# New orders of the attention stage's work on TensorE, VectorE, ScalarE and GpSimd

## The chip, the cores and the metric

The kernel runs on one core of a Trainium2 chip, in one launch. The metric is device time in microseconds: the median of several runs. Three runs of the kernel before gave 2009.73 us (2008.56 to 2012.47).

## The reference, cut to what matters

A one-layer vision tower on 64 images of 196 patches, width 192: a tokenizer (one matrix per patch position), attention without softmax, and a mixture of eight experts. All is fp32. The change touches the attention stage only:

```python
def attn(x, Wq, Wk, Wv, Wg, Wo, gn_weight, gn_bias):   # x: layer norm of h, (64, 196, 192)
    Q = xpos((x @ Wq).reshape(B, T, 6, 128), +1.0)      # rotary with decay
    K = xpos((x @ Wk).reshape(B, T, 6, 128), -1.0)
    V = (x @ Wv).reshape(B, T, 6, 64)
    scores = einsum('bihd,bjhd->bhij', Q, K) * 128 ** -0.5 * decay_mask(T)   # causal
    out = einsum('bhij,bjhv->bihv', scores, V)
    normed = group_norm(out)                            # per image and head, over T and 64
    return (normed * silu(x @ Wg)) @ Wo
h = h + attn(layernorm(h), ...)
h = h + ffn(layernorm(h), ...)   # routing: softmax, argmax, rank within the expert, capacity
```

## The kernel before, in words

The work goes through three stages: tokenize, attend, experts. `attend` takes the 64 images as 32 pairs. Each engine has its own program, a list of steps per pair written out by hand in a function `pair`, and the engines meet at semaphores. Pairs 0 to 3 are written out, pairs 4 to 31 are 14 rounds of a loop of two pairs (on each engine, `Fori(2, PAIRS // 2)`), and three further lists drain the pipeline. The pipeline is four pairs deep: while pair p is projected and scored (`now`), the last head pair of p-1 is finished, its group norm taken and its outputs gated (`gated`), p-2 is projected out and added to the residual (`added`), and the tokens of p-3 are routed and dispatched (`routed`).

Queries and keys of two heads (a head pair) are two *units*; a pair has six, n = 0 to 5. A unit is projected by TensorE (`project`) into one of two PSUM double banks `pj` as 128-row parts (L668, `wide`) and 64-row parts (L676, `narrow`), since 192 = 128 + 64. ScalarE copies it with halves exchanged (`swap`, L865), VectorE multiplies the unit itself by the cosine (`straighten`, L1041), GpSimd multiplies the copy by the sine (`turn`, L955) and adds the two (`rotate`, L963). `swapped` has two buffers. The next user of a bank waits for VectorE's or ScalarE's read of it. Values and gates go through the same two banks (`values`, `gates`; copied by L887, L900 and L1062).

Scores of a head pair and image (`scores`, L738, 64-row parts) go into the one `s_bank`; VectorE masks them (`decay`, L1051), and `outputs` (L752) multiplies them with the values into `o_bank`, which ScalarE copies (L873). From two statistics (L1068, L1075) and a small matmul (`group_statistics`) VectorE gets the group norm: variances, an inverse root in a seed and three steps of three instructions (L1096 to L1103), and the scale (`scale_groupnorm`, L1113 to L1115). ScalarE normalizes with it (L906, six instructions), VectorE gates (`gate_outputs`, L1121), and TensorE projects out (`project_out`, L772), which VectorE adds to the residual (L1133).

Routing: `shift_logits` (L1148 to L1151) and `choose_experts` (L1157 to L1159) on VectorE, a prefix sum on TensorE, `place_tokens` (L1182 to L1184), then four indirect DMAs that GpSimd issues (`dispatch`, L970). `add_residual` waits until rows dispatched two pairs earlier have landed.

Of the kernel before, what the change touches and what calls it, by code (L numbers as in the profile page):

```python
# [19 lines left out]
H = 6  # L20
# [482 lines left out]
def attend(nc, a, h_dram, z_dram, xT, prob, count, groups):  # L503
    with ExitStack() as ctx:
# [60 lines left out]
        QK_SLOT, G_SLOT = (0, 1, 0, 1, 1, 0), (0, 1)  # L565
# [96 lines left out]
        def _(pe):  # L662
# [21 lines left out]
            def project(p, par, n, wide_first):  # L684

                bank = pj[QK_SLOT[n]]
                if n == 0:
                    if later(p):
                        pe.wait_ge(qk_straight, p * 6)
                elif n == 1:  # L690
                    if later(p):
                        pe.wait_ge(g_gated, p * 2)
                elif n < 4:
                    pe.wait_ge(qk_straight, p * 6 + (n - 1))
                elif n == 4:
                    pe.wait_ge(v_copied, p * 2 + 2)
                else:
                    pe.wait_ge(g_gated, p * 2 + 1)
# [5 lines left out]
            def values(p, par, i, wide_first):  # L704

                bank = pj[i]
                pe.wait_ge(qk_straight, p * 6 + (3 + i))
# [5 lines left out]
            def gates(p, par, part, wide_first):  # L713

                bank = pj[G_SLOT[part]]
                if part == 0:
                    pe.wait_ge(v_copied, p * 2 + 1)
                else:
                    pe.wait_ge(qk_straight, p * 6 + 5)
# [22 lines left out]
            def outputs(p, hp):  # L742
# [3 lines left out]
                elif later(p):  # L746
                    pe.wait_ge(stats_read, p)
# [55 lines left out]
            def pair(r, par):  # L803
# [9 lines left out]
                if added:  # L813
                    project_out(p - 2, par, 0)
                if gated:
                    scores(p - 1, 1 - par, 2, 1)
                if now:
                    project(p, par, 2, False)
                if gated:
                    outputs(p - 1, 2)  # L820
                if added:
                    project_out(p - 2, par, 1)
                if now:
                    project(p, par, 3, True)
                    scores(p, par, 0, 0)
# [3 lines left out]
                    values(p, par, 0, False)  # L829
                if routed:  # L830
                    prefix(p - 3)
                if gated:
                    group_statistics(p - 1)
                if now:
                    values(p, par, 1, True)
                    scores(p, par, 0, 1)
                    gates(p, par, 0, False)
                    project(p, par, 4, True)
# [4 lines left out]
                    gates(p, par, 1, True)  # L843
# [14 lines left out]
        def _(act):  # L858
# [22 lines left out]
            def copy_values(p, i):  # L881
# [5 lines left out]
                act.activation(v[:, i], pj[i][:, :, 0:H * DV + E], ACT.Copy).then_inc(v_copied, 1)  # L887
# [22 lines left out]
            def pair(r, par):  # L910
                p = r * 2 + par
                now, gated, added, routed = live(p), live(p - 1), live(p - 2), live(p - 3)
                if now:
                    swap(p, 0)
                    swap(p, 1)
                if gated:
                    copy_outputs(p - 1, 1 - par, 2)
                if now:
                    swap(p, 2)
                if routed:  # L920
                    exponentiate(p - 3, 1 - par)
                if now:
                    swap(p, 3)
                    copy_values(p, 0)
                    copy_values(p, 1)
                    half_tanh(p, par, 0)
                    swap(p, 4)
                    swap(p, 5)
                    copy_outputs(p, par, 0)
                if gated:  # L930
                    normalize_outputs(p - 1, 1 - par, 0)
                if now:
                    half_tanh(p, par, 1)
                if gated:
# [16 lines left out]
        def _(pool):  # L951
# [28 lines left out]
            def pair(r, par):  # L980
# [6 lines left out]
                if now:  # L987
                    turn(p, 1)
                    rotate(p, par, 0)
                    rotate(p, par, 1)  # L990
                    turn(p, 2)
                    rotate(p, par, 2)
                    turn(p, 3)
                    rotate(p, par, 3)
                if routed:
                    dispatch(p - 3, 1 - par)
                if now:
# [3 lines left out]
                    rotate(p, par, 5)  # L1001

# [13 lines left out]
        def _(dve):  # L1016
# [169 lines left out]
            def pair(r, par):  # L1186
                p = r * 2 + par
                now, gated, added, routed = live(p), live(p - 1), live(p - 2), live(p - 3)
                if gated:
                    decay(p - 1, 2, 0)  # L1190
                if routed:
                    shift_logits(p - 3, 1 - par)
                if now:
                    straighten(p, par, 0)
                if added:
                    add_residual(p - 2, par, 0)
                if gated:
                    output_statistics(p - 1, 1 - par, 1)
                    decay(p - 1, 2, 1)
                if now:  # L1200
                    straighten(p, par, 1)
                if routed:
                    choose_experts(p - 3)
                if gated:
                    output_statistics(p - 1, 1 - par, 2).then_inc(stats_taken, 1)
# [617 lines left out]
```

## Time and profile before

| | |
|---|---|
| profiled execution | 2007.67 us, span 2005.6 us |
| attention stage | about 264 to 1480 us |
| TensorE busy over the span | 1836.5 us (92%) |
| VectorE | 1412.6 us (70%) |
| ScalarE | 749.2 us (37%) |
| GpSimd | 1014.8 us (51%) |
| mean granted TensorE clock | 0.946 |

Times are microseconds from the start of the span. PE is TensorE, DVE VectorE, ACT ScalarE, POOL GpSimd. A busy TensorE isn't one at its peak: matmuls overlap, so what one step takes is read from the starts of neighbouring steps.

### The profile page before, as it was taken

The numbers are of one execution on the slowest core, as the hardware profiler recorded it, in microseconds if no ns is written. First come the engines' busy times: TensorE is split into PE (matmuls) and PEld (weight loads), VectorE is DVE, ScalarE is ACT, GpSimd is POOL, SyncE is SP. The second block draws the span as 40 slices with busy tenths as digits, with TensorE's granted clock in tenths as the row PEclk, the third lists the DMA queues.
The fourth block names the chain that finished last, engine by engine and source line by source line (L and its number), as shares of the span: only waits on it lengthen the run. The fifth ranks groups of instructions, "written<-read, shape, count | busy, mean of one in ns | idle before, by whom it ended". The sixth has DMA issues, their size and how long they took to land. (4 is left out here: it accounts for less than half of the span.)

```text
span 2005.6 us, 41743 instructions
## 1 busy us (share of the span) xinstructions
PE 1836.5 (92%) x12324; PEld 1276.9 (64%) x12324; DVE 1412.6 (70%) x4191; ACT 749.2 (37%) x1800; POOL 1014.8 (51%) x709
## 2 busy tenths in 40 slices
PE   5778879999999999999999999999729999999997
PEld 2344446666666666666666666666518888888886
DVE  6888825777777777687786787777736767665654
ACT  4666623333333323323333333333214434444443
POOL 0000037677776777777777777677522222344343
PEclk8776679999999999999999999999959999999999
DMA  8999740000000100000000001000046555576662
GB/s 345 384 364 362 290 131 17 27 30 27 27 29 27 35 21 30 32 27 27 29 26 27 29 26 32 24 29 25 19 129 206 180 197 168 184 250 218 205 220 72
DMA packets 135263, 226.91 MB, mean 113 GB/s; under 512 B 35454, under 2 KB 103815, under 8 KB 135022
## 3 DMA queue, kind: packets, MB, share of 16 engines
q1 hardware_dynamic: 118862, 203.90, 29.8%
q0 software_dynamic: 14928, 20.88, 3.1%
q10 hardware_dynamic: 1360, 1.00, 0.2%
q14 instruction: 89, 0.73, 0.1%
q8 instruction: 24, 0.39, 0.1%
HBM read 180.53 MB, written 37.28 MB: 109 GB/s over the span
## 5 line engine op out<-in xcount | busy, mean ns | idle before, releaser
L955 POOL TENSOR_TENSOR att_swapped<-att_swapped,att_sin_t 128x784 f32<-128x784 f32 x192 | 355.6, 1852 | 416.5 <-ACT att_swapped L865 415.7
L963 POOL TENSOR_TENSOR att_rot<-att_rot,att_swapped 128x784 f32<-128x784 f32 x192 | 355.7, 1853 | 96.4 <-DVE att_rot L1041 91.0
L668 PE MATMUL pj<-att_x,att_wqk 128*128 128x392 f32 x768 | 298.8, 512 | 10.0 <-DMA att_sin_t<-in_c_sin 10.0
L865 ACT ACTIVATE att_swapped<-pj 128x784 f32<-128x784 f32 x192 | 158.0, 823 | 373.3 <-PE pj L676 295.6
L1722 POOL DMA_INDIRECT out<-ffn_y,ffn_token x112 | 115.0, 1027 | 280.3 <-DVE ffn_y L1468 255.1
L738 PEld LDWEIGHTS s_bank<-att_rot 64*128 64x128 f32 (+1 forms) x3072 | 211.4, 162 | 60.2 <-issue 11.2
L1051 DVE TENSOR_TENSOR att_sm<-s_bank,att_mask 128x528 f32<-128x528 f32 x192 | 135.7, 707 | 155.8 <-PE s_bank L738 113.1
L1693 ACT ACTIVATE ffn_hid<-ffn_h,ffn_b 128x256 f32<-128x256 f32 x336 | 134.9, 474 | 281.2 <-PE ffn_h L1605 279.8
L1618 PE MATMUL ffn_o<-ffn_w,ffn_hid 128*128 128x192 f32 x1344 | 229.2, 327 | 0.0
L1618 PEld LDWEIGHTS ffn_o<-ffn_w,ffn_hid 128*128 128x128 f32 x1344 | 217.0, 190 | 0.6 <-issue 0.3
L738 PE MATMUL s_bank<-att_rot 64*128 64x196 f32 (+1 forms) x3072 | 211.1, 276 | 5.5 <-POOL att_rot L963 5.5
L1041 DVE TENSOR_TENSOR att_rot<-pj,att_cos_t 128x784 f32<-128x784 f32 x192 | 186.2, 970 | 41.6 <-ACT att_swapped L865 35.8
L668 PEld LDWEIGHTS pj<-att_x,att_wqk 128*128 128x128 f32 x768 | 135.1, 190 | 114.6 <-issue 36.4
L676 PE MATMUL pj<-att_x,att_wqk 64*128 64x392 f32 x768 | 176.1, 536 | 16.8 <-DVE att_rot L1041 16.8
L970 POOL DMA_INDIRECT dispatched<-att_row,att_slot_i x128 | 135.2, 1056 | 108.1 <-DVE att_slot_i L1184 76.0
L424 PE MATMUL tok<-tok_patches,tok_mix 128*64 128x192 f32 x784 | 124.7, 459 | 44.3 <-DVE tok_mix L368 41.4
L1601 PE MATMUL ffn_h<-ffn_xfT,ffn_w 128*128 128x256 f32 x672 | 158.5, 386 | 0.8 <-ACT ffn_xfT L1684 0.8
L772 PE MATMUL m_bank<-att_wo,att_cc 128*128 128x200 f32 (+1 forms) x768 | 146.0, 340 | 11.2 <-DVE att_cc L1121 10.3
L772 PEld LDWEIGHTS m_bank<-att_wo,att_cc 128*128 128x128 f32 (+1 forms) x768 | 118.7, 167 | 32.3 <-DVE att_cc L1121 10.6
L1601 PEld LDWEIGHTS ffn_h<-ffn_xfT,ffn_w 128*128 128x128 f32 x672 | 127.4, 194 | 16.7 <-issue 1.4
L368 DVE SCALAR_TENSOR_TENSOR tok_mix<-tok_patches,tok_mwb,tok_mix 128x128 f32<-128x128 f32 x392 | 120.1, 348 | 21.1 <-ACT tok_mix L297 4.3
L873 ACT ACTIVATE att_cc<-o_bank 128x392 f32<-128x392 f32 x96 | 47.2, 491 | 198.5 <-PE o_bank L752 198.5
(167 smaller groups left out, 2751.9 us busy)
## 6 DMA issues: line engine op xcount, KB each, us to landing
tok_patches<-in_patches SPq DMA_DIRECT2D x98, 768.0 KB, 6.3
ffn_w<-in_w SPq DMA_DIRECT2D x112, 576.0 KB
att_x<-xT SPq DMA_DIRECT2D x32, 392.0 KB, 2.8
ffn_rows<-dispatched SPq DMA_DIRECT2D x56, 196.0 KB, 2.8
h_rows<-tok_hs SPq DMA_DIRECT2D x98, 96.5 KB, 5.6
att_hres<-h_rows SPq DMA_DIRECT2D x32, 193.0 KB
ffn_b<-in_b SPq DMA_DIRECT2D x56, 96.0 KB
ffn_fix_rows<-dispatched SPq DMA_DIRECT2D x24, 196.0 KB
```

Source lines behind the costliest of these rows:

```text
L668: ins = pe.matmul(out(side), lhs(side, slice(0, 128), 1 - side, side), rhs(side, slice(0, 128), 1 - side, side), start=first, stop=not first)
L676: ins = pe.matmul(out(side), lhs(side, at, side, 2), rhs(side, at, side, 2), start=first, stop=not first)
L738: ins = pe.matmul(s_bank[0:keys.stop - keys.start, j, t * N:t * N + N - keys.start], k[:, keys], q[:, keys.start:N], start=(part == 0), st ...
L772: ins = pe.matmul(m_bank[0:rows.stop - rows.start, t * (E + D):(t + 1) * (E + D)], cc[:, par, m, i, rows], wo[:, m], start=(m == 0), stop= ...
L865: act.activation(swapped[:, n % 2].rearrange("p t i n -> p t (i n)"), pj[QK_SLOT[n]][:, ::-1, 0:2 * N], ACT.Copy).then_inc(qk_swapped, 1)
L955: pool.tensor_tensor(swapped[:, n % 2], swapped[:, n % 2], sin_t[:, n % 2].unsqueeze(2).broadcast_to([128, 2, 2, N]), ALU.mult).then_inc(q ...
L963: pool.tensor_tensor(dst, dst, swapped[:, n % 2], ALU.add).then_inc(qk_rotated, 1)
L970: pool.indirect_dma_start(z_dram, bass.IndirectOffsetOnAxis(ap=slot_i[0:n, par, t:t + 1], axis=0), row[0:n, par, t, E:], None).then_inc(ro ...
L1041: dve.tensor_tensor(rot[:, head_slot(par, n // 2), n % 2], pj[QK_SLOT[n]][:, :, 0:2 * N].rearrange("p t (i n) -> p t i n", i=2), cos_t[:, ...
L1051: dve.tensor_tensor(sm[:, i], s_bank[:, :, 0:WIDE], mask[:, 2 * hp:2 * hp + 2], ALU.mult).then_inc(s_decayed, 1)
L1601: pe.matmul(h_out(m), w1[:, s, m * 128:(m + 1) * 128], xfT[:, s, 1 - m % 2], start=(m < 4), stop=False, skip_group_check=True)
L1618: ins = pe.matmul(o_bank[s % 2][:, t * D:(t + 1) * D], hid[:, s, m, t * 128:(t + 1) * 128], w2[:, s, m], start=(m == 0), stop=(m == FM - 1))
```

## The change

The same instructions are issued on every engine, except that some semaphores waited for are others. What moves:

- TensorE: unit 2 is projected ahead of the second scores of p-1, unit 3 ahead of the second output projection; values stand among units 3, 4 and 5, both in bank 0, the gates both in bank 1; the order of 128-row and 64-row parts inside a projection is another, so that scores stand between 64-row parts; the last outputs of p-1 come later.
- ScalarE: all of units 0 to 3 are copied first; the normalization stands behind the second gates' tanh.
- GpSimd: each turn is followed by its rotation where it can be; the dispatch is last in the list.
- VectorE: the logits and the choice of experts come first in the list, ahead of unit 0. The steps of the inverse root are spread between decays; the scale of the group norm comes behind unit 5; the slots and the gating are last.

The diff, without the parts that only follow from it:

```diff
@@ -562,7 +562,7 @@
-QK_SLOT, G_SLOT = (0, 1, 0, 1, 1, 0), (0, 1)
+QK_SLOT, V_SLOT, G_SLOT = (0, 1, 0, 1, 1, 0), (0, 0), (1, 1)
...
@@ -690,12 +690,14 @@
         elif n == 1:
             if later(p):
                 pe.wait_ge(g_gated, p * 2)
-        elif n < 4:
-            pe.wait_ge(qk_straight, p * 6 + (n - 1))
+        elif n == 2:
+            pe.wait_ge(qk_straight, p * 6 + 1)
+        elif n == 3:
+            pe.wait_ge(qk_straight, p * 6 + 2)
         elif n == 4:
+            pe.wait_ge(qk_straight, p * 6 + 4)
+        elif n == 5:
             pe.wait_ge(v_copied, p * 2 + 2)
-        else:
-            pe.wait_ge(g_gated, p * 2 + 1)
...
@@ -703,8 +705,11 @@

     def values(p, par, i, wide_first):

-        bank = pj[i]
-        pe.wait_ge(qk_straight, p * 6 + (3 + i))
+        bank = pj[V_SLOT[i]]
+        if i == 0:
+            pe.wait_ge(qk_straight, p * 6 + 3)
+        else:
+            pe.wait_ge(v_copied, p * 2 + 1)
...
@@ -714,9 +719,9 @@

         bank = pj[G_SLOT[part]]
         if part == 0:
-            pe.wait_ge(v_copied, p * 2 + 1)
+            pe.wait_ge(qk_straight, p * 6 + 5)
         else:
-            pe.wait_ge(qk_straight, p * 6 + 5)
+            pe.wait_ge(g_gated, p * 2 + 1)
...
@@ -743,8 +748,10 @@
         pe.wait_ge(s_decayed, p * 6 + (2 * hp + 2))
         if hp:
             pe.wait_ge(o_copied, p * 3 + hp)
-        elif later(p):
-            pe.wait_ge(stats_read, p)
+        else:
+            pe.wait_ge(v_copied, p * 2 + 2)
+            if later(p):
+                pe.wait_ge(stats_read, p)
...
@@ -812,35 +819,37 @@
             project(p, par, 1, False)
         if added:
             project_out(p - 2, par, 0)
+        if now:
+            project(p, par, 2, True)
         if gated:
             scores(p - 1, 1 - par, 2, 1)
         if now:
-            project(p, par, 2, False)
-        if gated:
-            outputs(p - 1, 2)
+            project(p, par, 3, False)
         if added:
             project_out(p - 2, par, 1)
         if now:
-            project(p, par, 3, True)
-            scores(p, par, 0, 0)
             if not later(p):
                 pe.wait_ge(weights_in, ALL_IN)
                 fold_switch()
-            values(p, par, 0, False)
+            values(p, par, 0, True)
+            scores(p, par, 0, 0)
+        if gated:
+            outputs(p - 1, 2)
+        if now:
+            project(p, par, 4, True)
+            scores(p, par, 0, 1)
+            values(p, par, 1, False)
+        if gated:
+            group_statistics(p - 1)
         if routed:
             prefix(p - 3)
-        if gated:
-            group_statistics(p - 1)
-        if now:
-            values(p, par, 1, True)
-            scores(p, par, 0, 1)
-            gates(p, par, 0, False)
-            project(p, par, 4, True)
+        if now:
+            gates(p, par, 0, True)
             scores(p, par, 1, 0)
             outputs(p, 0)
             project(p, par, 5, True)
             scores(p, par, 1, 1)
-            gates(p, par, 1, True)
+            gates(p, par, 1, False)
             outputs(p, 1)

     pe.wait_ge(ones_made, 1)
@@ -913,25 +922,22 @@
         if now:
             swap(p, 0)
             swap(p, 1)
+            swap(p, 2)
+            swap(p, 3)
         if gated:
             copy_outputs(p - 1, 1 - par, 2)
-        if now:
-            swap(p, 2)
         if routed:
             exponentiate(p - 3, 1 - par)
         if now:
-            swap(p, 3)
             copy_values(p, 0)
+            swap(p, 4)
             copy_values(p, 1)
             half_tanh(p, par, 0)
-            swap(p, 4)
+            copy_outputs(p, par, 0)
             swap(p, 5)
-            copy_outputs(p, par, 0)
+            half_tanh(p, par, 1)
         if gated:
             normalize_outputs(p - 1, 1 - par, 0)
-        if now:
-            half_tanh(p, par, 1)
-        if gated:
             normalize_outputs(p - 1, 1 - par, 1)
         if now:
             copy_outputs(p, par, 1)
@@ -985,20 +991,19 @@
         if gated:
             scale_logits(r - 1 + par, p - 1, 1 - par)
         if now:
+            rotate(p, par, 0)
             turn(p, 1)
-            rotate(p, par, 0)
             rotate(p, par, 1)
             turn(p, 2)
+            turn(p, 3)
             rotate(p, par, 2)
-            turn(p, 3)
             rotate(p, par, 3)
-        if routed:
-            dispatch(p - 3, 1 - par)
-        if now:
             turn(p, 4)
             rotate(p, par, 4)
             turn(p, 5)
             rotate(p, par, 5)
+        if routed:
+            dispatch(p - 3, 1 - par)

     pool.wait_ge(qk_weights_in, QK_IN)
     for r in range(2):
@@ -1186,72 +1191,72 @@
     def pair(r, par):
         p = r * 2 + par
         now, gated, added, routed = live(p), live(p - 1), live(p - 2), live(p - 3)
+        if routed:
+            shift_logits(p - 3, 1 - par)
+            choose_experts(p - 3)
+        if now:
+            straighten(p, par, 0)
         if gated:
             decay(p - 1, 2, 0)
-        if routed:
-            shift_logits(p - 3, 1 - par)
-        if now:
-            straighten(p, par, 0)
+        if now:
+            straighten(p, par, 1)
         if added:
             add_residual(p - 2, par, 0)
         if gated:
+            decay(p - 1, 2, 1)
+        if now:
+            straighten(p, par, 2)
+        if gated:
             output_statistics(p - 1, 1 - par, 1)
-            decay(p - 1, 2, 1)
-        if now:
-            straighten(p, par, 1)
-        if routed:
-            choose_experts(p - 3)
-        if gated:
-            output_statistics(p - 1, 1 - par, 2).then_inc(stats_taken, 1)
-            aggregate(p - 1)
         if added:
             add_residual(p - 2, par, 1)
-        if now:
-            straighten(p, par, 2)
-        if gated:
-            square_means()
-        if routed:
-            weigh_tokens(p - 3, 1 - par)
-        if added:
             row_statistics(p - 2, par)
         if now:
             straighten(p, par, 3)
-        if routed:
-            read_prefix(p - 3)
-        if now:
             if not later(p):
                 keep_switch()
             decay(p, 0, 0)
         if gated:
+            output_statistics(p - 1, 1 - par, 2).then_inc(stats_taken, 1)
+            aggregate(p - 1)
+            square_means()
+        if now:
+            straighten(p, par, 4)
+        if routed:
+            weigh_tokens(p - 3, 1 - par)
+        if now:
+            decay(p, 0, 1)
+        if gated:
             read_group_statistics(p - 1)
         if added:
             read_row_variances(p - 2, par)
+        if gated or added:
+            rsqrt_seed()
+        if now:
+            gates(p, par, 0)
+        if gated or added:
+            rsqrt_step()
+        if now:
+            decay(p, 1, 0)
+        if routed:
+            read_prefix(p - 3)
+        if gated or added:
+            rsqrt_step()
+            rsqrt_step()
+        if now:
+            decay(p, 1, 1)
+            straighten(p, par, 5)
+        if gated:
+            scale_groupnorm(p - 1)
+        if now:
+            gates(p, par, 1)
+            output_statistics(p, par, 0)
         if routed:
             place_tokens(p - 3, 1 - par)
-        if now:
-            decay(p, 0, 1)
-        if gated or added:
-            rsqrt_seed()
-            rsqrt_step()
-            rsqrt_step()
-            rsqrt_step()
-        if now:
-            gates(p, par, 0)
-        if gated:
-            scale_groupnorm(p - 1)
-        if now:
-            straighten(p, par, 4)
-            decay(p, 1, 0)
         if added:
             scale_rows(p - 2, par)
-        if now:
-            decay(p, 1, 1)
-            straighten(p, par, 5)
-            gates(p, par, 1)
         if gated:
             gate_outputs(p - 1, 1 - par)
-        if now:
-            output_statistics(p, par, 0)

     for r in range(2):
         for par in range(2):
```

## Rows read from the trace of the kernel before

**Rows 1.** Stretch; its us; busy us of PE, PEld, DVE, ACT, POOL; clock; DMA; GB/s.
```profile
300.00:1400.00 1100.00, 1065.88 (x7721) 691.31 (x7718) 821.09 (x2150) 357.48 (x656) 792.67 (x505) 1.00 0.09 27
```

**Rows 2.** Waits, TensorE, 300 to 1400 us: total, times, longest.
```profile
PE pj L676 <- DVE att_rot L1041: 16.8, 12, 1.4
PE pj L668 <- DVE att_rot L1041: 15.1, 28, 0.6
```

**Rows 3.** Timeline of VectorE, two pairs: start, us, instruction, [idle before <-releaser].
```profile
810.82 1.67 DVE L1121 SCALAR_TENSOR_TENSOR att_cc<-att_cc,att_gate 128x1176 f32<-128x1176 f32 x1 [0.76 <-ACT att_cc L906]
...
833.10 0.17 DVE L1184 CAST att_slot_i<-att_slot 128x4 uint32<-128x4 f32 x1
...
838.13 0.18 DVE L1114 TENSOR_TENSOR att_gb<-att_gm,att_ga 128x6 f32<-128x6 f32 x1
...
846.84 1.66 DVE L1121 SCALAR_TENSOR_TENSOR att_cc<-att_cc,att_gate 128x1176 f32<-128x1176 f32 x1 [0.75 <-ACT att_cc L906]
...
852.05 0.71 DVE L1051 TENSOR_TENSOR att_sm<-s_bank,att_mask 128x528 f32<-128x528 f32 x1 [3.02 <-issue]
852.68 1.54 DVE L1148 TENSOR_TENSOR att_logits<-att_row,att_ny 128x32 f32<-128x32 f32 x1
...
854.90 0.97 DVE L1041 TENSOR_TENSOR att_rot<-pj,att_cos_t 128x784 f32<-128x784 f32 x1
...
858.73 1.70 DVE L1159 TENSOR_TENSOR att_chosen<-att_pick,att_route 128x32 bf16<-128x32 f32 x1
...
884.45 1.67 DVE L1121 SCALAR_TENSOR_TENSOR att_cc<-att_cc,att_gate 128x1176 f32<-128x1176 f32 x1 [0.76 <-ACT att_cc L906]
```

**Rows 4.** Timeline of GpSimd, the same two pairs.
```profile
834.10 1.01 POOL L970 DMA_INDIRECT dispatched<-att_row,att_slot_i  x1 [1.71 <-DVE att_slot_i L1184]
...
839.25 1.87 POOL L955 TENSOR_TENSOR att_swapped<-att_swapped,att_sin_t 128x784 f32<-128x784 f32 x1
841.21 1.84 POOL L963 TENSOR_TENSOR att_rot<-att_rot,att_swapped 128x784 f32<-128x784 f32 x1
...
852.33 1.84 POOL L955 TENSOR_TENSOR att_swapped<-att_swapped,att_sin_t 128x784 f32<-128x784 f32 x1 [1.00 <-ACT att_swapped L865]
```

**Rows 5.** Timeline of TensorE, the same two pairs.
```profile
817.34 1.18 PE L738 MATMUL s_bank<-att_rot 64*128 64x196 f32 x16
818.35 0.88 PE L676 MATMUL pj<-att_x,att_wqk 64*128 64x392 f32 x4
...
826.04 1.07 PE L738 MATMUL s_bank<-att_rot 64*128 64x196 f32 x16
826.95 0.87 PE L676 MATMUL pj<-att_wv,att_x 64*128 64x392 f32 x4
...
842.36 1.07 PE L738 MATMUL s_bank<-att_rot 64*128 64x196 f32 x16
...
851.23 2.19 PE L772 MATMUL m_bank<-att_wo,att_cc 128*128 128x200 f32 x12
853.35 1.18 PE L738 MATMUL s_bank<-att_rot 64*128 64x196 f32 x16
855.93 0.93 PE L676 MATMUL pj<-att_x,att_wqk 64*128 64x392 f32 x4 [1.40 <-DVE att_rot L1041]
```

**Rows 6.** Timeline of ScalarE: copy of unit 5, first three normalizations.
```profile
842.57 0.82 ACT L865 ACTIVATE att_swapped<-pj 128x784 f32<-128x784 f32 x1 [3.52 <-PE pj L676]
...
843.67 1.42 ACT L906 ACTIVATE att_cc<-att_cc,att_gb,att_ga 128x196 f32<-128x196 f32 x3
```

**Rows 7.** Longest waits of TensorE in timelines; clock after the second.
```profile
1071.38 1.18 PE L738 MATMUL s_bank<-att_rot 64*128 64x196 f32 x16 [2.23 <-POOL att_rot L963]
...
1457.81 4.37 PE L772 MATMUL m_bank<-att_wo,att_cc 128*128 128x200 f32 x12 [10.28 <-DVE att_cc L1121]
...
1457.50:1462.50 5.00, 4.37 (x12) 3.25 (x12) 1.11 (x6) 0.42 (x3) 0.00 (x0) 0.50 0.03 9
```

**Rows 8.** DMA issues, 400 to 1300 us: KB where known, us to landing.
```profile
dispatched<-att_row,att_slot_i POOLq DMA_INDIRECT x96, 2.7
```

More of the change, by code:

```diff
@@ L886, in copy_values @@
                     act.wait_ge(z_scaled, p)
-                act.activation(v[:, i], pj[i][:, :, 0:H * DV + E], ACT.Copy).then_inc(v_copied, 1)
+                act.activation(v[:, i], pj[V_SLOT[i]][:, :, 0:H * DV + E], ACT.Copy).then_inc(v_copied, 1)
             def half_tanh(p, par, part):
@@ L1197, in pair @@
                 if gated:
-                    output_statistics(p - 1, 1 - par, 1)
                     decay(p - 1, 2, 1)
-                if now:
-                    straighten(p, par, 1)
-                if routed:
-                    choose_experts(p - 3)
-                if gated:
-                    output_statistics(p - 1, 1 - par, 2).then_inc(stats_taken, 1)
-                    aggregate(p - 1)
-                if added:
-                    add_residual(p - 2, par, 1)
                 if now:
@@ L1211, in pair @@
                 if gated:
-                    square_means()
-                if routed:
-                    weigh_tokens(p - 3, 1 - par)
+                    output_statistics(p - 1, 1 - par, 1)
                 if added:
+                    add_residual(p - 2, par, 1)
                     row_statistics(p - 2, par)
@@ L1228, in pair @@
                     read_row_variances(p - 2, par)
-                if routed:
-                    place_tokens(p - 3, 1 - par)
-                if now:
-                    decay(p, 0, 1)
                 if gated or added:
                     rsqrt_seed()
+                if now:
+                    gates(p, par, 0)
+                if gated or added:
                     rsqrt_step()
+                if now:
[3 more added lines that the diff above has]
+                if gated or added:
                     rsqrt_step()
@@ L1242, in pair @@
                 if now:
-                    straighten(p, par, 4)
-                    decay(p, 1, 0)
+                    gates(p, par, 1)
+                    output_statistics(p, par, 0)
+                if routed:
+                    place_tokens(p - 3, 1 - par)
                 if added:
                     scale_rows(p - 2, par)
-                if now:
-                    decay(p, 1, 1)
-                    straighten(p, par, 5)
-                    gates(p, par, 1)
                 if gated:
                     gate_outputs(p - 1, 1 - par)
-                if now:
-                    output_statistics(p, par, 0)
             for r in range(2):
```

## The prediction

> **What bounds the kernel now.** I read the busy shares by stretch first, then the waits of TensorE, then its timeline over two pairs, then what VectorE and GpSimd did at the waits. The attention stage (300 to 1400 us) has TensorE busy 97% at granted clock 1.00, VectorE 75%, GpSimd 72%, ScalarE 32% [rows 1]. TensorE's idle time there is 34 us, nearly all of it in two waits for a unit that VectorE straightens [rows 2]: 28 times 0.54 us, and 12 times 1.40 us. The second belongs to every other pair. From one gating of outputs (L1121) to the next takes 36.02 us, then 37.61 us [rows 3]; the long one follows the end of a loop round. There VectorE waits 3.02 us for nothing that the profile names, 5.21 us from the start of L1121 (846.84) to the next instruction that isn't of the round before (852.05). The next one, L1148, takes 1.54 us though it handles 32 elements per partition, since it ends when GpSimd's turn ends (852.68 + 1.54 = 854.22; 852.33 + 1.84 = 854.17) [rows 3, 4]. L1159, as small, takes 1.70 us. So VectorE instructions with two operands in SBUF wait for a GpSimd product that is under way. They don't wait for a dispatch: L1114 took 0.18 us beside one [rows 3, 4].
>
> So a pair is TensorE's own work, 36.02 - 0.54 = 35.48 us, plus what VectorE makes it wait. There are 31 such steps, 13 of them with a round's end (the 12 waits of 1.40 us and one round whose long wait was for GpSimd).
>
> **TensorE's order.** The new order has 12 changes between 128-row and 64-row matmuls in a pair instead of 14. One costs 0.10 us: scores between 64-row parts take 0.91 us (826.04 to 826.95), scores after a 128-row part 1.01 us (817.34 to 818.35) [rows 5]. Work per pair becomes 35.48 - 0.20 = 35.28 us. I see no further change of it: the same matmuls are issued.
>
> **The chain to the gating.** I count from the start of a pair's last scores (S11, 842.36). From there to the first output projection nothing changes but the order inside a gate projection, so TensorE reaches that projection 851.23 - 842.36 = 8.87 us later and its end at 853.35 - 842.36 = 10.99 us [rows 5]. Today scores stand there and unit 2 comes a microsecond later; in the new kernel unit 2 itself stands there, so VectorE has a microsecond less to straighten unit 0.
>
> The scale of the group norm moves from behind the first gates to behind the straightening of unit 5. Unit 5's copy by ScalarE starts 0.21 us after S11 and takes 0.82 [rows 5, 6]; GpSimd's turn follows at 1.1 and, by the spacing 839.25 to 841.21, its rotation 1.96 us later, at 3.1, ending at 4.9 [rows 4]. VectorE first decays the scores (about 1.2 to 1.8) and straightens unit 5 (to 2.7). The three small products of the scale then fall on the turn and the rotation: the first goes when the turn ends (3.0), the third at the latest when the rotation ends. The scale is ready at 5.1; without any holding it would be 3.3. I take 5.1, since rows 3 show each such case held. ScalarE's six normalizations take 2.75 us (three took 1.42 us, 843.67; the next three start as soon) [rows 6], so the gating starts at 8.0. Today it starts at 846.84 - 842.36 = 4.48 [rows 3, 5]. It comes 3.5 us later.
>
> **A pair without a round's end.** The gating takes 1.67 us of which I take 0.3 off, as GpSimd is then dispatching. Behind it now stand the four small steps of the logits and the three of the choice, 0.22 us each (after L1148 three take 854.90 - 854.22 = 0.68 us), both ahead of the straightening of unit 0 (0.97 us): 8.0 + 1.3 + 1.55 + 0.97 = 11.85 us. TensorE wants it at 10.99. It waits 0.9 (0.5 of that already ahead of the output projection, which needs the gating), and I add 0.1 for refilling: 36.3 us against 36.02. The 0.54 us wait goes, this one comes.
>
> **A pair behind a round's end.** Now the logits come 5.21 us after the gating's start, at 13.2. GpSimd gets its slots at about 6.9 (scale, second gates 0.56, statistics 0.62, the three steps of placing), starts to dispatch 0.83 us later (833.10 + 0.17 to 834.10) and needs 5.15 us for the four (834.10 to 839.25), so its next turn runs from 12.9 to 14.75 [rows 3, 4]. The logits are held until it ends; 0.68 + 0.64 + 0.97 us later unit 0 is straight, at 17.0. TensorE waits 6.0 us, with refilling 6.3: 41.6 us. Without the holding it is 40.0. The same sum made for today gives 4.48 + (854.90 - 846.84) + 0.97 = 13.51 us, and unit 2 started at 855.93 - 842.36 = 13.57 [rows 3, 5], so I trust it.
>
> A wait of 6 us may cost the clock as well. [...] I take 1.5, as 6 us is far above the wait that did nothing: 43.1 us.
> [...]
>
> **What is hidden.** Dispatch at the end of a pair: the next residual sum waits for rows to land. The last of four is issued near 11.6 and lands 2.7 us after [rows 8], 14.3; VectorE gets there at 13.3 and loses 1.0 us, but the decay behind it is wanted only after the next scores, near 15.2. If landing took 2 us more, that would show. Steps of the inverse root: they now lie between GpSimd's rotation of unit 4 and its turn of unit 5, when it has nothing to do, so none is held; were that cover gone, each could be held up to 1.84 us. Values and gates in other banks: each copy ends a microsecond or more before the bank is wanted. The later unit swaps wait for rotations, with 0.6 us to spare before the first values. SP's loads of x and residuals keep a whole pair of slack.
>
> **Sum.** 13 x (43.1 - 37.61) = 71; 17 x (36.3 - 36.02) = 5 (the 18th is the first, which fills); fill and drain go through the later gating and the landing wait, 0 to 10, I take 5. Together +81 us on the profiled execution's 2007.67 us (span 2005.6, 2.1 around it): 2089. The median of the three runs lies 2 us above that execution: 2091. With the ends of the unknown prices, 40.0 with full clock and 43.7: 13 x 2.4 = 31, with 5 and 0 to 10, gives 2045; 13 x 6.1 = 79, with 15, gives 2104.
>
> **Rivals.**
> [...]
> [...]
>
> *The round's end is hidden (the other side).* Were VectorE's instructions there at once, these pairs would also take 36.3 us: 13 x (36.3 - 37.61) = -17, with 5 and 5: 2003. It decides from the logits starting less than 1.8 us after the gating starts (then 13 pairs gain more than the 10 us lost elsewhere). If the scale is also not held, no pair waits: 13 x (35.28 - 37.61) - 17 x 0.74 = -43: 1967. For it: TensorE alone is 35.28 us. Against: 5.21 us in rows 3, with an identical end of the list.
>
> *VectorE is held more often.* One more holding on the path in each pair is 31 x 1.84 = 57 us on top: 2148. For it: GpSimd is 72% busy. Against: the new places of the small steps mostly lie in its gaps.
>
> *Gain and loss cancel.* If only the scale is never held (ready at 3.3, gating at 6.2), and the logits run ahead of the turn, plain pairs find no wait (35.28) and those behind a round's end take 35.28 + 2.9 + 0.3 = 38.5: 13 x 0.9 - 17 x 0.74 + 5 = +4, or 2014. The change then does what it says for TensorE and no more.
>
> **Chances.** Forecast 0.64 (its own range 2045 to 2104), shrinking round's end 0.13, other side 0.11, more holdings 0.07, cancelling 0.05. About 0.2% (4 us) is what a measurement tells from no change: faster 0.11, same 0.04, slower 0.85. The range 2012 to 2110 leaves out the other side and more holdings, 0.18 together.
>
> **What would show it.** Right: L1121 starts about 8 us after S11; idle on TensorE ahead of output projection 0 (about 0.5 us in every pair) and of unit 2 behind a round's end (about 5.5 us), released by L1041; L1148 or L1149 above 1 us at a turn; pairs of about 36.3 and 42 to 44 us in turn; granted clock below 1.00 in attention. Wrong: pairs all near 35.3 us; no wait ahead of unit 2; the scale's three products unheld; scores or second outputs as the new wait.

## The result, and the profile after

The changed kernel takes 2080.01 us (median of four runs, 2078.36 to 2080.39) beside 2010.49 us before: a ratio of 1.0344, interval 1.0326 to 1.0362. The span of the profiled execution grew from 2005.6 to 2077.7 us, by 72.1. Lines have moved: the gating of outputs is L1126 (was L1121), straightening L1046, the four steps of the logits L1153 to L1156 (were L1148 to L1151), the choice of experts L1162 to L1164, the last product of the scale L1120, the decay L1056, the scores L743, the output projection L779, and on GpSimd the turn L961, the rotation L969 and the dispatch L976.

First the stretch of attention, the one of [rows 1], with two short stretches at one round's end (the columns are those of [rows 1]):

```profile
300.00:1400.00 1100.00, 1028.45 (x7290) 661.98 (x7287) 731.33 (x2020) 343.15 (x617) 745.68 (x474) 0.96 0.08 26
880.80:885.70 4.90, 0.07 (x1) 0.00 (x0) 2.67 (x7) 0.00 (x0) 3.14 (x3) 0.76 0.11 36
885.80:890.00 4.20, 4.20 (x8) 1.97 (x10) 1.88 (x3) 0.00 (x0) 4.07 (x3) 0.50 0.00 0
```

TensorE's busy time in the 1100 us fell by 37 us, and its granted clock from 1.00 to 0.96. The second and third rows say where both happen: TensorE idles 4.9 us and is then granted 0.50 for the next 4.2 us. The waits of TensorE in this stage (total, times, longest), against those of [rows 2], are now:

```profile
PE pj L668 <- DVE att_rot L1046: 60.1, 14, 4.9
PE m_bank L779 <- DVE att_cc L1126: 9.6, 28, 0.4
```

Next TensorE's timeline over a plain pair's output projection, and then over the pair behind the round's end (start, length, instruction, idle before it). The row at 869.31 is S11, the last scores of a pair, from which the prediction counts:

```profile
842.71 2.30 PE L779 MATMUL m_bank<-att_wo,att_cc 128*128 128x200 f32 x12 [0.30 <-DVE att_cc L1126]
845.15 1.58 PE L668 MATMUL pj<-att_x,att_wqk 128*128 128x392 f32 x4
...
869.31 1.07 PE L743 MATMUL s_bank<-att_rot 64*128 64x196 f32 x16
...
876.61 1.58 PE L668 MATMUL pj<-att_x,att_wqk 128*128 128x392 f32 x4
878.58 2.29 PE L779 MATMUL m_bank<-att_wo,att_cc 128*128 128x200 f32 x12 [0.39 <-DVE att_cc L1126]
885.76 2.98 PE L668 MATMUL pj<-att_x,att_wqk 128*128 128x392 f32 x4 [4.89 <-DVE att_rot L1046]
888.67 1.63 PE L676 MATMUL pj<-att_x,att_wqk 64*128 64x392 f32 x4
890.14 1.07 PE L743 MATMUL s_bank<-att_rot 64*128 64x196 f32 x16
```

Both pairs wait for the gating ahead of output projection 0. Only the second waits 4.89 us ahead of unit 2, and unit 2 then takes 4.38 us (885.76 to 890.14). VectorE's timeline of that time shows why (the last instruction of the round is L1126):

```profile
841.27 1.38 DVE L1126 SCALAR_TENSOR_TENSOR att_cc<-att_cc,att_gate 128x1176 f32<-128x1176 f32 x1 [1.00 <-ACT att_cc L915]
...
872.34 0.17 DVE L1119 TENSOR_TENSOR att_gb<-att_gm,att_ga 128x6 f32<-128x6 f32 x1
872.54 1.70 DVE L1120 TENSOR_TENSOR att_gb<-att_gnb,att_gb 128x6 f32<-128x6 f32 x1
...
877.06 1.38 DVE L1126 SCALAR_TENSOR_TENSOR att_cc<-att_cc,att_gate 128x1176 f32<-128x1176 f32 x1 [1.23 <-ACT att_cc L915]
880.31 0.19 DVE L1153 TENSOR_TENSOR att_logits<-att_row,att_ny 128x32 f32<-128x32 f32 x1 [1.86 <-issue]
880.53 0.19 DVE L1154 TENSOR_TENSOR att_logits<-att_logits,att_swb 128x32 f32<-128x32 f32 x1
882.89 0.19 DVE L1155 TENSOR_REDUCE att_zmax<-att_logits 128x4 f32<-128x32 f32 x1 [2.17 <-issue]
883.11 0.94 DVE L1156 TENSOR_TENSOR att_logits<-att_logits,att_zmax 128x32 f32<-128x32 f32 x1
...
884.73 0.97 DVE L1046 TENSOR_TENSOR att_rot<-pj,att_cos_t 128x784 f32<-128x784 f32 x1
...
919.77 1.38 DVE L1126 SCALAR_TENSOR_TENSOR att_cc<-att_cc,att_gate 128x1176 f32<-128x1176 f32 x1 [0.99 <-ACT att_cc L915]
```

From gating to gating the plain pair takes 877.06 - 841.27 = 35.79 us (before 36.02), the pair behind the round's end 919.77 - 877.06 = 42.71 us (before 37.61, [rows 3]). GpSimd's timeline beside it, to compare with [rows 4]:

```profile
872.36 1.85 POOL L969 TENSOR_TENSOR att_rot<-att_rot,att_swapped 128x784 f32<-128x784 f32 x1
876.59 1.02 POOL L976 DMA_INDIRECT dispatched<-att_row,att_slot_i  x1 [2.38 <-DVE att_slot_i L1189]
877.91 1.51 POOL L976 DMA_INDIRECT dispatched<-att_row,att_slot_i  x1 [0.30 <-issue]
...
882.17 1.83 POOL L961 TENSOR_TENSOR att_swapped<-att_swapped,att_sin_t 128x784 f32<-128x784 f32 x1
```

The rotation ends at 874.21, and L1120, six elements wide, at 874.24. The turn ends at 884.00, and L1156 at 884.05. Each small product ends with the large one. The turn itself starts as the last of the four dispatches ends, 12.86 us after S11; in the kernel before, the turn that held L1148 started 9.97 us after S11 (852.33 in [rows 4], 842.36 in [rows 5]).

The account of the 72.1 us: 13 pairs with 42.7 - 37.6 us are 66; 17 plain pairs with -0.23 are -4; with a few irregular pairs the stretch from first to last gating is 65.7 us longer. The first gating comes 4.8 us later (340.7, was 335.8), and from the last to the end it is 550.8 us, was 549.2.

### The profile page after: what moved, and what is told of

It reads as the page before. It is cut to its first block and busy times, and to the rows that moved or that the text cites. A ratio compares the mean times of both kernels' runs of the same rounds, so it can differ in the third digit from the quotient of the medians.

```text
span 2077.7 us, 41755 instructions
## 1 busy us (share of the span) xinstructions
PE 1867.8 (90%) x12324; PEld 1290.8 (62%) x12324; DVE 1368.1 (66%) x4191; ACT 755.2 (36%) x1800; POOL 1016.1 (49%) x709
## 5 line engine op out<-in xcount | busy, mean ns | idle before, releaser
L961 POOL TENSOR_TENSOR att_swapped<-att_swapped,att_sin_t 128x784 f32<-128x784 f32 x192 | 354.3, 1850 | 517.2 <-ACT att_swapped L874 516.3
L668 PE MATMUL pj<-att_x,att_wqk 128*128 128x392 f32 x768 | 322.8, 545 | 77.4 <-DVE att_rot L1046 65.0
L969 POOL TENSOR_TENSOR att_rot<-att_rot,att_swapped 128x784 f32<-128x784 f32 x192 | 353.8, 1847 | 43.4 <-DVE att_rot L1046 35.8
L743 PEld LDWEIGHTS s_bank<-att_rot 64*128 64x128 f32 (+1 forms) x3072 | 217.2, 164 | 59.8 <-issue 9.1
L1046 DVE TENSOR_TENSOR att_rot<-pj,att_cos_t 128x784 f32<-128x784 f32 x192 | 186.2, 970 | 85.1 <-ACT att_swapped L874 57.2
L743 PE MATMUL s_bank<-att_rot 64*128 64x196 f32 (+1 forms) x3072 | 208.5, 274 | 1.6 <-POOL att_rot L969 1.6
L976 POOL DMA_INDIRECT dispatched<-att_row,att_slot_i x128 | 144.0, 1125 | 132.1 <-DVE att_slot_i L1189 99.6
L1056 DVE TENSOR_TENSOR att_sm<-s_bank,att_mask 128x528 f32<-128x528 f32 x192 | 134.9, 702 | 110.5 <-PE s_bank L743 83.2
L676 PE MATMUL pj<-att_x,att_wqk 64*128 64x392 f32 x768 | 184.2, 559 | 0.0
L779 PE MATMUL m_bank<-att_wo,att_cc 128*128 128x200 f32 (+1 forms) x768 | 147.5, 343 | 23.1 <-DVE att_cc L1126 21.6
L424 PE MATMUL tok<-tok_patches,tok_mix 128*64 128x192 f32 x784 | 131.8, 481 | 36.0 <-DVE tok_mix L368 33.2
L779 PEld LDWEIGHTS m_bank<-att_wo,att_cc 128*128 128x128 f32 (+1 forms) x768 | 120.0, 168 | 60.9 <-DVE att_cc L1126 26.5
L915 ACT ACTIVATE att_cc<-att_cc,att_gb,att_ga 128x196 f32<-128x196 f32 x192 | 88.2, 537 | 72.6 <-DVE att_gb L1120 72.6
```

The costliest lines, as they stand in the source:

```text
L668: ins = pe.matmul(out(side), lhs(side, slice(0, 128), 1 - side, side), rhs(side, slice(0, 128), 1 - side, side), start=first, stop=not first)
L676: ins = pe.matmul(out(side), lhs(side, at, side, 2), rhs(side, at, side, 2), start=first, stop=not first)
L743: ins = pe.matmul(s_bank[0:keys.stop - keys.start, j, t * N:t * N + N - keys.start], k[:, keys], q[:, keys.start:N], start=(part == 0), st ...
L779: ins = pe.matmul(m_bank[0:rows.stop - rows.start, t * (E + D):(t + 1) * (E + D)], cc[:, par, m, i, rows], wo[:, m], start=(m == 0), stop= ...
L961: pool.tensor_tensor(swapped[:, n % 2], swapped[:, n % 2], sin_t[:, n % 2].unsqueeze(2).broadcast_to([128, 2, 2, N]), ALU.mult).then_inc(q ...
L969: pool.tensor_tensor(dst, dst, swapped[:, n % 2], ALU.add).then_inc(qk_rotated, 1)
```

## The experiments

**VectorE's round's end taken out.** Theory: the whole loss sits at the end of VectorE's loop round. If so, writing its rounds out one after the other, which leaves every order unchanged, takes the loss away.

```diff
-            with dve.Fori(2, PAIRS // 2) as r:
-                chain.enter(r - 2, PER_ROUND)
+            for r in range(2, PAIRS // 2):
                 for par in range(2):
                     pair(r, par)
-            chain.leave(PAIRS // 2 - 2)
```

> The changed kernel with VectorE's 28 looped pairs written out one after another, so that VectorE has no round's end; the other engines keep their loops. Theory (the long wait ahead of unit 2 comes from VectorE's round's end): the 13 pairs of 42.7 us become 35.8 us like their neighbours, 13 x 6.9 = 90 us less, about 1990 us, no wait of TensorE above 0.5 us in the stage, clock 1.00. Rival (the late dispatch delays GpSimd's turns and with them every second pair): nothing changes, 2070 to 2080 us.

Measured: 1992.59 us, ratio to before 0.9904 (0.9885 to 0.9922), 87 us below the changed kernel. All but a few pairs take 35.73 to 35.76 us, and the clock stays at 1.00. TensorE's waits in the stage:

```profile
PE m_bank L779 <- DVE att_cc L1126: 10.3, 30, 0.4
PE pj L668 <- DVE att_rot L1046: 3.1, 3, 1.7
```

Of the 60 us, 57 have gone, and the wait for the gating stays, so the theory holds. On what the pause at the round's end is, the row of the queue that the profile names instruction gives a hint (packets, MB, share). In the changed kernel, 877 to 884 us, it reads

```profile
q14 instruction: 3, 0.02, 1.0%
```

and in this one, over a stretch of 44 us, 840 to 884,

```profile
q14 instruction: 1, 0.01, 0.1%
```

So this queue moves three packets within the 7 us that hold the two pauses of 1.86 and 2.17 us; with the rounds written out, it moves one in 44 us, and the logits follow the gating at once (L1126 from 842.97, 1.38 us; L1153 at 844.27). Over the whole run its packets fall from 89 (0.73 MB) to 41 (0.34 MB). The row names no engine, and that the packets and the pauses belong together is read from times and counts alone; the written-out form also drops the loop's counter and branch, and why the second pause falls behind the second instruction was not tested.

**The same edit on the kernel before.** Theory: without round's ends the two orders are nearly equal. Rival: the new order is worse by itself.

> The kernel before with VectorE's 28 looped pairs written out. Theory: its 13 pairs of 37.6 us become 36.0 us, 13 x 1.6 = 21 us less, about 1989 us, so that without round's ends the two orders differ by a few us only. Rival (the new order is slower in itself): this one stays ahead of the changed kernel without round's ends by 20 us or more.

Measured: 1989.39 us, ratio 0.9888 (0.987 to 0.9906), nearly all pairs 35.84 us. So the round's end cost the old order 21 us and costs the new one 87. Without it the new order is 3 us slower, and not in its pairs, which are 0.1 us shorter: its first gating comes 2.9 us later (341.45, against 338.51).

**The wait filled with useless matmuls.** Is unit 2 slow (4.38 us) for the granted clock of 0.50 that follows the wait? Nineteen products of a constant tile are put in front of unit 2 in the first pair of each looped round; they write a bank whose content has already been read, so no result changes.

```diff
+            def fill(p, n):
+                pe.wait_ge(o_copied, p * 3 - 1)
+                for _ in range(n):
+                    pe.matmul(o_bank[:, 0:112], block64[:], block64[:, 0:112], start=True, stop=True)
...
                     project_out(p - 2, par, 0)
+                if par == 0 and not isinstance(r, int):
+                    fill(p, 19)
```

> The changed kernel with 19 matmuls of no use (128x128 by 128x112, into a bank that nobody reads then) between the first output projection and unit 2, in the looped pairs behind a round's end alone: 4 to 4.7 us of work where TensorE now waits 4.9 us. Theory (the wait costs 2.2 us of half clock on top, as unit 2 takes 4.38 instead of 2.18 us): those pairs fall from 42.7 to about 40.5 us, 13 x 2.2 = 28 us less, some 4 us back for the first looped pair, which has no wait to fill: 2056 us, clock 1.00 in the stage. Rival (unit 2 is slow for another reason, a cold start of any wait): 2080 us or more, unit 2 still above 4 us.

Measured: 2056.61 us, ratio 1.022 (1.0201 to 1.0239), 23 us below the changed kernel. TensorE at one round's end (a product shows as two records):

```profile
872.97 2.29 PE L779 MATMUL m_bank<-att_wo,att_cc 128*128 128x200 f32 x12 [0.39 <-DVE att_cc L1133]
875.09 4.39 PE L813 MATMUL o_bank<-att_block 128*128 128x112 f32 x38
880.15 1.58 PE L668 MATMUL pj<-att_x,att_wqk 128*128 128x392 f32 x4 [0.67 <-DVE att_rot L1053]
881.67 0.93 PE L676 MATMUL pj<-att_x,att_wqk 64*128 64x392 f32 x4
882.43 1.07 PE L743 MATMUL s_bank<-att_rot 64*128 64x196 f32 x16
```

Unit 2 takes 2.28 us (880.15 to 882.43) instead of 4.38, the clock over these and over 300 to 1400 us is 1.00, and the pairs behind a round's end fall from 42.71 to 40.63. The wait is as long as before, only occupied; what is won is the clock alone, 2.1 us per round. Thirteen rounds make 27 us; the first looped pair, which has no round's end ahead of it, loses 3.9 us to its products (39.70 us).

**Unit 0 straightened ahead of the logits.** TensorE waits for L1046, which stands behind seven small steps at the start of a pair. This puts it ahead of them.

```diff
+                if now:
+                    straighten(p, par, 0)
                 if routed:
                     shift_logits(p - 3, 1 - par)
                     choose_experts(p - 3)
-                if now:
-                    straighten(p, par, 0)
                 if gated:
                     decay(p - 1, 2, 0)
```

> The changed kernel with the logits and the choice of experts behind the straightening of unit 0 instead of ahead of it. Theory: behind a round's end unit 0 is straight 1.6 to 4 us earlier, as it needs neither these seven steps nor waits for GpSimd's turn; TensorE's wait falls from 4.9 to between 0.6 us (unit 0 before VectorE's second pause) and 3.2 us (behind it), with little or no loss of clock: 1997 to 2036 us. Rival (the late dispatch or the late gating alone sets the wait): 2070 to 2080 us.

A miss: 2088.61 us, ratio 1.0382 (1.0361 to 1.0403). The waits of TensorE and, below, VectorE at one round's end:

```profile
PE s_bank L743 <- DVE att_sm L1056: 62.2, 13, 5.4
PE m_bank L779 <- DVE att_cc L1126: 9.5, 28, 0.4
PE pj L668 <- DVE att_rot L1046: 6.1, 13, 0.7
```

```profile
807.13 0.97 DVE L1046 TENSOR_TENSOR att_rot<-pj,att_cos_t 128x784 f32<-128x784 f32 x1 [1.71 <-issue]
808.02 0.19 DVE L1153 TENSOR_TENSOR att_logits<-att_row,att_ny 128x32 f32<-128x32 f32 x1
810.04 0.98 DVE L1154 TENSOR_TENSOR att_logits<-att_logits,att_swb 128x32 f32<-128x32 f32 x1 [1.83 <-issue]
...
811.28 1.73 DVE L1156 TENSOR_TENSOR att_logits<-att_logits,att_zmax 128x32 f32<-128x32 f32 x1
813.04 1.75 DVE L1162 SCALAR_TENSOR_TENSOR att_rank<-att_logits,att_expert 128x32 f32<-128x32 f32 x1
...
815.28 0.71 DVE L1056 TENSOR_TENSOR att_sm<-s_bank,att_mask 128x528 f32<-128x528 f32 x1
```

The wait ahead of unit 2 has shrunk as expected, but the decay (L1056), which the next scores need, still stands behind the seven small steps, and three of these are held (0.98, 1.73 and 1.75 us; with VectorE's rounds written out each takes 0.19). In the changed kernel GpSimd idles 1.65 us ahead of its rotation of unit 0, which needs that straightening. With unit 0 straight early it computes nearly without a break (turn from 809.12, rotation from 811.12, turn from 812.91), and each of the three held steps ends within 0.1 us of one of these (811.02, 813.01 and 814.79, against 810.97, 812.94 and 814.73). What the expectation left out is the next reader in VectorE's list.

**The scale moved back, ahead of unit 5.** Theory: the gating is late because the scale is.

```diff
+                if gated:
+                    scale_groupnorm(p - 1)
                 if now:
                     decay(p, 1, 1)
                     straighten(p, par, 5)
-                if gated:
-                    scale_groupnorm(p - 1)
-                if now:
                     gates(p, par, 1)
```

> The changed kernel with the group norm's scale ahead of the last decay and unit 5, where GpSimd has nothing to do, instead of behind unit 5. Theory: the scale is ready 1 us after S11 instead of 4.9, so the gating starts at 5.6 instead of 7.75 (now ScalarE's second tanh comes last), no output projection waits, plain pairs take 35.35 us; behind a round's end the logits run about at the time of GpSimd's next turn (11.8) and are held by it, unit 0 is straight near 15.2, a wait of 4.2 us with loss of clock, 41.6 us: 13 x 1.05 + 17 x 0.45 + 2, 2055 us. If the logits get ahead of the turn: 2025 to 2035. Rival (the place of the scale is of no account beside the round's end): 2076 to 2082 us.

Measured: 2049.79 us, ratio 1.0189 (1.0174 to 1.0205). The gating starts 5.5 to 5.6 us after S11, and the waits for it vanish. Plain pairs take 34.74 us, 0.6 less than expected; behind a round's end it is 40.9 to 42.7, with a wait of 4.4 to 4.6 us (one pair 39.3, with 2.5), little shorter than before: here L1162 is held where L1156 was. VectorE, then GpSimd's turn:

```profile
867.47 2.52 DVE L1162 SCALAR_TENSOR_TENSOR att_rank<-att_logits,att_expert 128x32 f32<-128x32 f32 x1
```

```profile
868.08 1.84 POOL L961 TENSOR_TENSOR att_swapped<-att_swapped,att_sin_t 128x784 f32<-128x784 f32 x1
```

L1162 ends with the turn (869.99 against 869.92), but begins 0.6 us before the turn's shown start; why is open. The turn ends 13.77 us after S11 (869.92 against 856.15), where the changed kernel has 14.69. So 2.2 us won at the gating are only 0.9 at the turn, and the theory is right for the plain pairs but leaves most of the loss behind a round's end in place.

**The scale left in place, but not held.** The middle product is written to a free corner of PSUM, so the last product has one operand in SBUF and not two.

```diff
-                chain.link(dve.tensor_tensor(gb[:], gm[:], ga[:], ALU.mult))
-                dve.tensor_tensor(gb[:], gnb[:].unsqueeze(2).broadcast_to(wide), gb[:], ALU.subtract).then_inc(scale_ready, 1)
+                shift = s_bank[:, 0, 400:400 + 2 * NP].rearrange("p (n i) -> p n i", i=2)
+                chain.link(dve.tensor_tensor(shift, gm[:], ga[:], ALU.mult))
+                dve.tensor_tensor(gb[:], gnb[:].unsqueeze(2).broadcast_to(wide), shift, ALU.subtract).then_inc(scale_ready, 1)
```

(The scores of head pair 2 also wait for `scale_ready`, before they overwrite the corner.)

> The changed kernel with the middle product of the scale written to PSUM (an unused part of the scores' bank, the scores that overwrite it wait for the scale), so that the last of the three has one operand in SBUF only. Its place in the list is unchanged. Theory (an instruction with two operands in SBUF is held by GpSimd's rotation): the last product takes 0.2 instead of 1.70 us, the gating starts 1.5 us earlier, at 6.2; plain pairs 35.35 us, behind a round's end about 42.0: 2060 us. Rival (it is held since its engine's write or its chain is slow): still 1.7 us, 2078 to 2082 us.

Measured: 2050.53 us, ratio 1.0198 (1.0181 to 1.0214). VectorE first, then GpSimd's rotation at that place:

```profile
860.19 0.17 DVE L1122 TENSOR_TENSOR s_bank<-att_gm,att_ga 128x6 f32<-128x6 f32 x1
860.40 0.16 DVE L1123 TENSOR_TENSOR att_gb<-att_gnb,s_bank 128x6 f32<-128x6 f32 x1
```

```profile
860.21 1.86 POOL L971 TENSOR_TENSOR att_rot<-att_rot,att_swapped 128x784 f32<-128x784 f32 x1
```

The same product at the same place in the list, inside the rotation, takes 0.16 us instead of 1.70. So in this pair of runs the holding goes with the second operand in SBUF, as the prediction took from [rows 3, 4]. The gating starts 6.2 us after S11, plain pairs take 35.3 us, those behind a round's end 40.3 to 42.1.

**Both: rounds written out and the scale early.**

> The changed kernel with VectorE's pairs written out and the scale early, both edits together. Theory: no wait of TensorE above 0.2 us is left in a pair, 35.35 us instead of 35.74: 31 x 0.39 = 12 us less than with the pairs written out alone, 1978 to 1981 us, ahead of the kernel before and of its written-out form (1989). Rival: 1990 to 1993 us.

Measured: 1963.90 us, ratio 0.9763 (0.975 to 0.9776), 47 us below the kernel before and the fastest of all. All but a few pairs take 34.80 to 34.81 us, and TensorE is busy 1091.56 of the 1100 us. That is 15 us better than expected. Where these come from is seen in TensorE's rows around output projection 0, with the wait (the rounds written out, scale late) and without it (this kernel):

```profile
878.26 1.58 PE L668 MATMUL pj<-att_x,att_wqk 128*128 128x392 f32 x4
880.15 2.30 PE L779 MATMUL m_bank<-att_wo,att_cc 128*128 128x200 f32 x12 [0.31 <-DVE att_cc L1126]
882.55 1.58 PE L668 MATMUL pj<-att_x,att_wqk 128*128 128x392 f32 x4
884.06 0.93 PE L676 MATMUL pj<-att_x,att_wqk 64*128 64x392 f32 x4
```

```profile
864.44 1.58 PE L668 MATMUL pj<-att_x,att_wqk 128*128 128x392 f32 x4
865.86 2.19 PE L779 MATMUL m_bank<-att_wo,att_cc 128*128 128x200 f32 x12
867.89 1.48 PE L668 MATMUL pj<-att_x,att_wqk 128*128 128x392 f32 x4
869.30 0.93 PE L676 MATMUL pj<-att_x,att_wqk 64*128 64x392 f32 x4
```

From the unit ahead of the projection to the second part of unit 2 (starts) are 5.80 us (878.26 to 884.06) against 4.86 (864.44 to 869.30): 0.94 us, the whole difference of the pairs (35.74 - 34.81). Of these 0.31 is the shown wait for the gating. A second wait is nearly hidden, a gap of 0.10 us ahead of unit 2, which starts 0.06 us after VectorE has straightened unit 0:

```profile
881.53 0.96 DVE L1046 TENSOR_TENSOR att_rot<-pj,att_cos_t 128x784 f32<-128x784 f32 x1
```

In this kernel the same step ends at 866.39, 1.5 us ahead of unit 2. So two waits with 0.41 us of shown idle cost 0.94. The rest stands in the rows: at each of the two waits the neighbours overlap by 0.16 us where there is no wait (866.02 against 865.86, 868.05 against 867.89), and the two instructions behind the waits are shown 0.11 and 0.10 us longer (2.30 against 2.19, 1.58 against 1.48).

**One edit of the change alone.** In the kernel before, only the scale is moved to where the change has it, behind the straightening of unit 5.

```diff
-                if gated:
-                    scale_groupnorm(p - 1)
-                if now:
                     straighten(p, par, 4)
...
                     straighten(p, par, 5)
+                if gated:
+                    scale_groupnorm(p - 1)
+                if now:
                     gates(p, par, 1)
```

> The kernel before with one edit of the change alone: the group norm's scale behind unit 5. Theory (the late gating is the step that the round's end then magnifies): gating 3 to 3.5 us later, plain pairs 37 to 38.5 us, behind a round's end 41 to 43.5 with a loss of clock: 2075 to 2125 us. Rival (the place of the scale costs nothing in a list that puts the logits behind the first decay): 2008 to 2015 us.

Measured: 2100.55 us, ratio 1.0435 (1.0408 to 1.0461). The gating starts 8.13 us after S11 instead of 4.48; plain pairs take 38.28 us, those behind a round's end 40.0 to 42.9. This single edit costs 89 us, more than the whole change. But it costs in other places: some 2.3 us in every plain pair, where the change loses nothing, and TensorE's longest total is now a wait of the scores for a decay (27.0 us, 12 times). So it shows that a late gating is dear in the old order, not what it costs in the new one. The other edits together gain 20 us when the scale is late. Which of them does, the place of the dispatch among them, was not tried one by one.

## Why the prediction was right

The mechanism was in the main the one named: a late gating, a round's end on VectorE that the new order meets badly, a long wait of TensorE and a loss of clock. The forecast of 2091 us is 11 above what came. Two things weigh differently than a reader of the prediction may take them. What ends last behind a round's end is GpSimd's turn, as in the prediction's own sum (end at 14.75 us; measured 14.69), and not the gating. And the late scale accounts for 30 of the 69 us only (2080.01 against 2049.79 with the scale early); the other 39 remain with the gating at 5.5 us and vanish with the round's end. Which of the other edits makes the round's end dearer than in the old order, the logits ahead of unit 0 or the dispatch ahead of the turn, no run separates. By its steps:

- *Gating 8.0 us after S11*: 7.75 (869.31 to 877.06). *Scale ready at 5.1, held by the rotation*: 4.93 (874.24); left unheld, the gating comes at 6.2, as the rival of gain and loss had it. A late scale alone makes the old order slower by 4.35%.
- *A plain pair 36.3 us, 0.9 of it waits*: 35.79, with 0.30 shown ahead of the output projection and 0.14 ahead of unit 2. The mis-sized term is TensorE's own work, taken as 35.28: I subtracted from 36.02 only the wait that the profile shows. Where no wait is left a pair takes 34.8, so 35.28 still held about 0.5 us that belongs to waits. Against 34.81 the waits cost 0.98, which is the 0.9 and 0.1 of the prediction.
- *A pair behind a round's end 43.1 us, range 40.0 to 43.7*: 42.71. The wait was 4.89 and 0.39 us in place of 6.0, since L1153 and L1154 ran between two pauses, before GpSimd's turn, and of the steps behind the second pause only L1156 was held (0.94 us). The clock cost 2.1 us (4.38 against 2.28 for unit 2 with the wait filled), with 0.50 granted behind 4.89 us. No run shows the 1.5 us that the prediction adds for the clock (41.6 to 43.1); the runs showed these 2.1, which is what the 43.7 of its range takes. The wait that did nothing is the one of 2.23 us in [rows 7], with 1.00 granted behind it (1071.40 to 1072.50). The wait with its refilling and TensorE's own work were each taken about 0.5 too long and the clock 0.6 too short, so that 42.71 comes out so near is partly luck.
- *Fill and drain 5 us*: 4.8 and 1.5.
- *Dispatch and its landing hidden*: in the sense that was meant, the landing, yes: VectorE idles 1.85 us ahead of a residual sum in plain pairs, released by the landing rows, and TensorE waits for none of it. But the dispatch's place sets the start of the turn that holds L1156.
- *Rivals*: the round's end neither shrank nor was hidden; its pauses are 1.86 and 2.17 us, against one of 3.02 before. Had it been hidden, the written-out version shows what would have come: 1992.59 us, inside the 2003 and 1967 of that rival. More holdings is what the run with unit 0 ahead of the logits made, in the pairs behind a round's end.

## What to carry to other kernels

Read the end of a loop round on every engine, not only on the busiest one: here an engine with slack pauses about 4 us there (1.86 and 2.17), and an edit that used up this slack paid for it every round (42.71 us, where the pair took 37.61); writing the loop out is worth 21 us for the order before and 87 for this one. Before moving a small step, see what GpSimd does at the new place (a small VectorE step with two operands in SBUF took 1.70 us beside its rotation, 0.16 with one), and put one operand elsewhere if it must stay. Short waits of TensorE cost more than twice their shown length here (0.94 us for 0.41): look for a second one hidden behind the first.

## What the runs showed of the hardware that was not expected

- The dispatch that starts while the gating is under way ends 0.98 us after the gating (877.91 + 1.51 against 877.06 + 1.38) and so takes 1.51 us; with the scale early the first of the four is the late one, 1.60 us. The one that starts ahead of the gating is not stretched (876.59, 1.02 us). That the gating causes it is read from the times. In plain pairs this price is hidden; behind a round's end the turn that holds L1156 starts when the dispatch ends, so there 0.4 us of it lie on the path, by these rows.
- Behind one pause of 4.89 us on TensorE the granted clock was 0.50 for the unit behind it (885.80 to 890.00); behind the wait of 0.67 us (the filled version, 880.20 to 882.40) it was 1.00. Waits of 2.5 to 4.6 us, with the scale early and with the scale unheld, cost as well: unit 2 then took 3.4 to 4.4 us, not always the same behind the same wait (3.68 and 4.38 behind 4.40 us, at 871.46 and 564.43 with the scale early).
